# First attention of a two-layer cross-attention kernel: four batches unrolled into sixteen head groups, context keys projected once in the opening

## The chip, the core and the metric

The kernel runs on one core of a Trainium2 chip. The metric is the device time of one execution in microseconds (us); 1,729.63 us is the median of three runs of the kernel before (1,725.74 to 1,729.72). The engines are PE (TensorE; its weight loads stand as PEld), DVE (VectorE), ACT (ScalarE), POOL (GpSimd) and SP, which issues most transfers.

## What is computed

Two layers, each a cross attention and an MLP, on x of 4 x 512 tokens and a context of 4 x 64 tokens, 512 wide, 16 heads of 32. The change touches the attention of the first layer alone:

```python
x = layer_norm(hidden_states, ln1_w, ln1_b)
q = (x @ q_w + q_b)                      # 4 x 512 tokens, 16 heads of 32
k = (encoder_hidden_states @ k_w + k_b)  # 4 x 64 context tokens
v = (encoder_hidden_states @ v_w + v_b)
scores = jnp.einsum('bhqd,bhkd->bhqk', q, k) * scale
attn = jax.nn.softmax(jnp.where(mask, scores, mask_value), axis=-1)
out = jnp.einsum('bhqk,bhkd->bhqd', attn, v)
hidden = out @ cproj_w + cproj_b + residual
```

Then come this layer's MLP and the second layer, whose queries are the 512 tokens of a batch and whose keys are its 64 context tokens and these 512.

## The kernel before

All matrices are split into a high and a low part of 32-bit floats in a reduced form, and each product is three matmuls (high x high, high x low, low x high). A projection of 512 x 512 for 128 columns is therefore 4 x 3 = 12 matmuls of 128 x 512. ACT writes the high part from PSUM, DVE (`split_lo`, line 1378) the low part; the bank is free when DVE is done.

The first attention (`attention0` on each engine) goes through the four batches. A batch has four *groups* of four heads (G = 4; c is the group in the batch). PE's jobs in a batch are: **T0 to T3**, turning the normalised tokens (line 1855, four transposes each); **C**, turning the context tokens (1862); **K0, K1**, projecting them to keys (1873, 24 matmuls of 64 columns each); **V**, values (1883); **Q0 to Q3**, queries by group (1897); **scores** of a group (1913, and 1915 for the mask's row; 16 matmuls in two halves, banks 2 and 3); **turn** of the probabilities (1926, 8 transposes, banks 4 and 5); **out**, probabilities times values (1937, 6 matmuls, banks 6 and 7); and **P** (pO, O), the output projection by token tile (1948). T, C, K, V, Q and P share banks 0 and 1 in turn: a job can start when the job before the last has been evacuated (semaphore `pb0_free`).

Between scores and out a group goes through DVE (`less_max`: reduce 1454 and subtract 1457, twice), ACT (`exp`, 1044), DVE (`inv_sum`: reduce 1464 and reciprocal 1467), POOL (`probs`, the product, 881), PE (turn), ACT and DVE (`p_hi_`, 1051; `p_lo_`, 1378), PE (out).

The order on each engine is written out by hand. `batch(b, kind)` is built three times: FRONT for batch 0, BODY in a hardware loop for batches 1 and 2, and REAR for batch 3. A batch prepares the next: C, T0 to T3, K0 and K1 of batch b + 1 stand in PE's order between the groups of batch b, and P of batch b - 1 stands there too. On POOL, `spread` (870) copies the keys of the next batch into a block form by head; `residual` (890) adds a bias to the tokens that P is added to; in REAR, `mlp_group_weights` loads and splits the MLP's first weights (794, 798, 783, 787), two pieces behind each group's products. On DVE `norm0_stats` (1316) and `norm0_apply` (1328) normalise the next batch's tokens; `sqrt` on ACT (991) and a small `Exp` (1068) switch its function table and back.

Of the kernel before, what the change touches and what calls it, by code (L numbers as in the profile page):

```python
# [26 lines left out]
F32 = mybir.dt.float32  # L27
# [121 lines left out]
FIRST0 = ["C", "T0", "K0", "T1", "K1", "T2", "T3", "Q0", "Q1"]  # L149


def results0(first, last):

    p = (lambda *ts: []) if first else (lambda *ts: [f"pO{t}" for t in ts])
    n = (lambda *us: []) if last else (lambda *us: [f"n{u}" for u in us])
    out = ["Q2", "V"] + p(0) + ["Q3"]
    out += n("C") + p(1) + n("T0", "K0", "T1", "K1", "T2")
    out += p(2) + n("T3") + p(3) + n("Q0")
    out += n("Q1")
    return out + ([f"O{t}" for t in range(TT)] if last else [])  # L160


FRONT, BODY, REAR = "front", "body", "rear"
UNITS0 = {FRONT: results0(True, False), BODY: results0(False, False), REAR: results0(False, True)}
USES0 = len(UNITS0[BODY])
BEGIN0 = {FRONT: len(FIRST0), BODY: len(FIRST0) + len(UNITS0[FRONT]) - USES0}
BEGIN0[REAR] = BEGIN0[BODY]


def use0(u, kind=None):  # L170


    return FIRST0.index(u) if kind is None else BEGIN0[kind] + UNITS0[kind].index(u)


def since(b, per, n):


    return b * per + ((max(n, 0) if isinstance(b, int) and b == 0 else n) + ONE)
# [54 lines left out]
def program(nc, x, ctx, mask_bool, mask_int, w, x1, xm, x2, q_parts, k_parts, out):  # L234
# [4 lines left out]
    with es:  # L239
# [33 lines left out]
        def cut(arena, sizes):  # L273
# [36 lines left out]
        xT0_, cT0_, qg_, KB_, VB_, kk_, KM_, first_, PT_, aT_ = cut(RA, [  # L310
            2 * KT * S, 2 * KT * P, 2 * 2 * S, 2 * G * HG * C, 2 * G * PAIRS * P, 2 * G * C,
            B * HG * C, P, 2 * PAIRS * 2 * S, 2 * KT * S])
# [5 lines left out]
        kk = kk_.rearrange("p (h n) -> p h n", h=2)  # L318
        PT = PT_.rearrange("p (r a h n) -> p r a h n", r=2, a=PAIRS, h=2)
        aT = aT_.rearrange("p (h k n) -> p h k n", h=2, k=KT)  # L320
        tok0_, res0_, ex_, pn_, ctok0, kf, HM, mx_, sm_, rc_, wk_ = cut(FA, [
            TT * D, TT * D, 2 * S, 4 * S, D, G * C, HG, 16, 16, 16, KT * D])
        tok0 = tok0_.rearrange("p (t n) -> p t n", t=TT)
        res0 = res0_.rearrange("p (t n) -> p t n", t=TT)
        ex = ex_.rearrange("p (r n) -> p r n", r=2)
        pn = pn_.rearrange("p (r n) -> p r n", r=4)
# [63 lines left out]
        w0_kv = sem("w0_kv")  # L390
        w0_qo = sem("w0_qo")
# [41 lines left out]
        res_loaded = sem("res_loaded")  # L433
# [51 lines left out]
        def _(sp):  # L485
            def inputs0(nb):
                sp.dma_start(tok0, tokens(x)[:, ds(nb, 1), :, :]).then_inc(tok_loaded, 16)
                for i in range(2):
                    sp.dma_start(ctok0[i * C:(i + 1) * C, :], ctx[ds(nb, 1), :, :].rearrange("o c d -> (o c) d"))\
                        .then_inc(ctx_loaded, 16)  # L490
# [9 lines left out]
            inputs0(0)  # L500
            for name in order:
# [13 lines left out]
            sp.wait_ge(w0_kv, KT + ONE)  # L515
# [6 lines left out]
            def attention0():  # L522
                src, dst = tokens(x), tokens(x1)

                def residual(b, t):
                    sp.dma_start(res0[:, t:t + 1, :], src[:, ds(b, 1), t:t + 1, :]).then_inc(res_loaded, 16)

                def store(b, t):
                    sp.dma_start(dst[:, ds(b, 1), t:t + 1, :], res0[:, t:t + 1, :]).then_inc(stored, 16)

                def batch(b, kind):
                    if kind != REAR:

                        wait_apart(sp, (pb0_full, since(b, USES0, BEGIN0[kind] - 2)))
                        inputs0(b + 1)
                    for t in range(TT):
# [5 lines left out]
                        if kind == REAR and t == 0:  # L542

                            wait_apart(sp, (w0_qo, 2 * KT + ONE))
                            for q in range(4):
                                tokens_ahead(LAYERS[0], q)
# [8 lines left out]
                with sp.Fori(1, B - 1) as b:  # L555
                    batch(b, BODY)
# [1762 lines left out]
```

## Time and profile before

| what | value |
|---|---|
| median of three runs | 1,729.63 us |
| the profiled execution | 1,726.7 us |
| its span | 1,724.9 us |
| PE busy, share of the span | 1,580.2 us, 92% |
| DVE busy | 986.1 us, 57% |
| ACT busy | 692.6 us, 40% |
| POOL busy | 549.4 us, 32% |
| first attention, from the start of the span to the first matmul of the MLP | 317.8 us |

The profile is of one execution, which took 1,726.7 us; its span is what the trace covers. PE's busy share is high over the whole span, but matmuls are pipelined and the share is a mean over stages: the first attention is the stage in which PE waits most. A row of the timeline gives start, duration, engine, line, operation and tiles, and in brackets how long the engine had been idle before and what ended that. A row of a windows table gives busy time of each engine in a stretch, with TensorE's granted clock as a part of 2.4 GHz.

### The profile page before, as it was taken

To read this page: it belongs to the slowest core of one execution; us is meant where nothing else is said; L and a number is where in the kernel's file an instruction comes from. 1 tells how busy PE (TensorE), PEld (TensorE's weight loads), DVE (VectorE), ACT (ScalarE), POOL (GpSimd) and SP (SyncE) were. 2 spreads that over 40 slices of the span, in tenths; PEclk is the share of its full clock that TensorE was granted. 3 is DMA by queue.
4 is the path that set the end of the run, shared out by engine and by line. 5 is a ranking of instruction groups with operands and counts; after the bars stand their busy time and mean duration, and the time that the engine had idled before them with its cause. 6 is when DMAs were issued, how large, how long until landed. Compare 5 with 4: busy or idle time off the path is not lost.

```text
span 1724.9 us, 23381 instructions
## 1 busy us (share of the span) xinstructions
PE 1580.2 (92%) x7033; PEld 1209.8 (70%) x7033; DVE 986.1 (57%) x1629; ACT 692.6 (40%) x1275; POOL 549.4 (32%) x543
## 2 busy tenths in 40 slices
PE   4778787989999999799999999999987899999998
PEld 4667675767787878676666667666753677887886
DVE  4664656475333243377867886786888564333332
ACT  3443333332111111267837866783876341111110
POOL 3232235510404060534614543461476502122000
PEclk9888989999999999899999999999987999999999
DMA  5001104500101032632322422232231601000011
GB/s 184 7 31 44 55 31 140 213 19 13 37 3 46 0 110 76 207 102 85 115 83 87 128 70 99 85 122 77 97 94 43 214 13 34 16 24 25 0 49 49
DMA packets 60411, 126.19 MB, mean 73 GB/s; under 512 B 9989, under 2 KB 10378, under 8 KB 60322
## 3 DMA queue, kind: packets, MB, share of 16 engines
q1 hardware_dynamic: 53282, 102.13, 17.9%
q0 software_dynamic: 7040, 23.07, 4.3%
q8 instruction: 31, 0.51, 0.1%
q14 instruction: 58, 0.48, 0.1%
HBM read 90.25 MB, written 34.60 MB: 72 GB/s over the span
## 4 chain that ended last, share of the span: by engine, by line
PE 72%; DVE 13%; issue 6%; ACT 5%; DMA 3%; POOL 1%; SPq 0%; DVEq 0%; ACTq 0%; POOLq 0%
PE bank L2227 19%; PE bank L2239 19%; PE bank L2075 6%; DVE RA L1378 4%; PE bank L2111 3%; PE bank L2125 3%; PE bank L2088 3%; PE bank L2126 3%; PE bank L2134 3%; PE bank L2071 3%; PE bank L1873 2%; PE bank L1897 2%; PE bank L1948 2%; DMA RA<-rows_ 1%; DVE FA L1617 1%
## 5 line engine op out<-in xcount | busy, mean ns | idle before, releaser
L2239 PE MATMUL bank<-W,RA 128*128 128x512 f32 x1536 | 377.9, 397 | 7.0 <-DVE RA L1378 6.7
L2227 PE MATMUL bank<-RA,W 128*128 (+1 forms) x1536 | 374.8, 396 | 2.8 <-issue 2.3
L2239 PEld LDWEIGHTS bank<-W,RA 128*128 128x128 f32 x1536 | 286.2, 188 | 78.6 <-DVE RA L1378 11.4
L2227 PEld LDWEIGHTS bank<-RA,W 128*128 128x128 f32 x1536 | 286.9, 188 | 74.9 <-issue 6.0
L928 POOL TENSOR_TENSOR RA<-FA,RA 128x512 fp32r<-128x512 f32 (+1 forms) x160 | 224.2, 1406 | 316.3 <-ACT FA L1197 316.1
L1270 ACT ACTIVATE FA<-bank,cols 128x512 f32<-128x512 f32 x128 | 88.2, 689 | 541.3 <-PE bank L2227 541.2
L1772 DVE CAST RA<-FA 128x512 fp32r<-128x512 f32 x128 | 62.9, 492 | 354.5 <-ACT FA L1270 354.5
L1378 DVE TENSOR_TENSOR RA<-FA,RA 128x512 fp32r<-128x512 f32 (+1 forms) x292 | 241.0, 826 | 8.2 <-ACT RA L1017 2.1
L1196 ACT ACTIVATE RA<-bank 128x512 fp32r<-128x512 f32 (+1 forms) x320 | 191.3, 598 | 107.3 <-PE bank L2111 98.0
L1617 DVE TENSOR_REDUCE FA<-bank 128x1 f32<-128x512 f32 x256 | 172.9, 687 | 66.8 <-PE bank L2088 59.4
L1197 ACT ACTIVATE FA<-bank 128x512 f32<-128x512 f32 (+1 forms) x320 | 190.4, 595 | 0.0
L2111 PE MATMUL bank<-RA 98*128 98x512 f32 x320 | 142.9, 447 | 5.3 <-DMA RA<-rows_ 3.5
L2125 PE MATMUL bank<-RA 128*65 128x512 f32 x320 | 134.8, 421 | 9.9 <-DVE RA L1378 5.3
L2075 PE MATMUL bank<-RA,W 128*128 128x512 f32 (+1 forms) x576 | 137.3, 357 | 2.0 <-DVE RA L1378 1.7
L2126 PE MATMUL bank<-RA 128*65 128x512 f32 x320 | 131.7, 412 | 0.0
L1378 DVE TENSOR_TENSOR RA<-bank,RA 128x512 fp32r<-128x512 f32 (+1 forms) x124 | 82.8, 679 | 83.7 <-ACT RA L985 32.4
L2075 PEld LDWEIGHTS bank<-RA,W 128*128 128x128 f32 x576 | 97.4, 191 | 33.8 <-DVE FA L1602 5.7
L2088 PE MATMUL bank<-RA 97*128 97x512 f32 x256 | 105.5, 419 | 10.6 <-issue 6.2
L787 POOL TENSOR_TENSOR W<-raw,W 128x512 fp32r<-128x512 f32 (+1 forms) x88 | 110.9, 1260 | 7.3
L1807 DVE TENSOR_TENSOR FA<-bank,FA 128x512 f32 (+1 forms) x128 | 86.8, 690 | 38.4 <-PE bank L2239 37.8
L2111 PEld LDWEIGHTS bank<-RA 98*128 98x128 f32 x320 | 63.0, 197 | 44.0 <-ACT FA L1197 27.6
L783 POOL TENSOR_SCALAR W<-raw 128x512 fp32r<-128x512 f32 (+1 forms) x88 | 56.2, 639 | 110.7 <-PE bank L2239 51.8
(157 smaller groups left out, 1821.7 us busy)
## 6 DMA issues: line engine op xcount, KB each, us to landing
RA<-k_parts SPq DMA_DIRECT2D x96, 144.0 KB
FA<-after_layer SPq DMA_DIRECT2D x12, 1024.0 KB, 5.9
RA<-q_parts SPq DMA_DIRECT2D x96, 128.0 KB
k_parts<-FA SPq DMA_DIRECT2D x16, 576.0 KB, 3.0
after_att<-FA SPq DMA_DIRECT2D x32, 256.0 KB, 2.0
q_parts<-FA SPq DMA_DIRECT2D x16, 512.0 KB, 2.6
raw<-in_L_xattn_mlp_w_dram POOLq DMA_DIRECT2D x32, 256.0 KB, 3.4
RA<-after_att SPq DMA_DIRECT2D x10, 512.0 KB, 6.7
```

Source lines behind the costliest of these rows:

```text
L928: pool.tensor_tensor(pl[0:m, r, :], pf[0:m, r, :], ph[0:m, r, :].bitcast(F32), ALU.subtract).then_inc(p_lo_pool, 1)
L1196: act.activation(ph[0:m, r, :], src, ACT.Exp, scale=SCALE1)
L1197: act.activation(pf[0:m, r, :], src, ACT.Exp, scale=SCALE1).then_inc(p_exp, 1)
L1378: dve.tensor_tensor(dst, src, hi.bitcast(F32), ALU.subtract).then_inc(sem_, 1)
L1617: dve.tensor_reduce(nm_main[:, TT * j + t:TT * j + t + 1], bank[2 + i % 2][:, :], AX_X, ALU.max, negate=True).then_inc(mm_free, 1)
L2075: op = pe.matmul(dst[:, 0:m], W[:, "QK".index(kind[0]), a, k, c * P:(c + 1) * P], src[:, d, k, :], start=start, stop=stop)
L2088: pe.matmul(bank[2 + i % 2][:, :], QS[0:ROWMAX, c % 2, j, t * P:(t + 1) * P], KS[0:ROWMAX, c % 2, j, C:NK], start=True, stop=True).then_in ...
L2111: pe.matmul(bank[4 + n % 2][:, :], KS[0:ROWMAX + 1, c % 2, j, k0:k0 + P], QS[0:ROWMAX + 1, c % 2, j, :], start=True, stop=True).then_inc(s ...
L2125: pe.matmul(o, v, ph[:, n % PRING, :], start=(t == 0), stop=False)
L2126: pe.matmul(o, v, pl[:, n % PRING, :], start=False, stop=(t == TT)).then_inc(pv_step, 1)
L2227: op = pe.matmul(bank[FC1_BANK[i]][:, :], W[:, slot, a, k, i * P:(i + 1) * P], yT_[:, ds(b * (2 * KT * S) + (d * KT + k) * S, S)], start=( ...
L2239: op = pe.matmul(bank[4 + t][:, :], gs[:, a, i, t * P:(t + 1) * P], W[:, slot + 1, d, i, :], start=(i == 0 and a == 0 and d == 0), stop=(i ...
```

## The change

The hardware loop goes. The sixteen groups of all batches (`GROUPS = B * G`, group g = 4 b + c) are written out one after another by one function `group(g)` on each engine, and a table names the jobs of banks 0 and 1 that stand ahead of the turn of group g and between its turn and its out:

```diff
+HEAD0 = ["C0", "C1"] + [f"T0.{k}" for k in range(KT)] + ["K0", "K1", "Q0", "Q1"]
+def units0(g):
+    b, c = divmod(g, G)
+    first, last = b == 0, b == B - 1
+    if c == 0 and first:
+        plan = ["V0", f"Q{g + 2}"], []
+    elif c == 0:
+        plan = [f"Q{g + 2}"], [f"P{b - 1}.0"] if last else [f"P{b - 1}.0", f"P{b - 1}.1"]
+    elif c == 1 and last:
+        plan = [f"Q{g + 2}"], [f"P{b - 1}.1"]
+    elif c == 1:
+        plan = [f"Q{g + 2}", f"T{b + 1}.0"], ([] if first else [f"P{b - 1}.2"]) + [f"T{b + 1}.1"]
+    elif c == 2 and last:
+        plan = [], [f"P{b - 1}.2"]
+    elif c == 2:
+        plan = [f"T{b + 1}.2"] + ([] if first else [f"P{b - 1}.3"]) + [f"T{b + 1}.3"], [f"Q{g + 2}"]
+    elif last:
+        plan = [], [f"P{b - 1}.3"]
+    else:
+        plan = [f"Q{g + 2}"], [f"V{b + 1}"]
+    return plan
+TAIL0 = [f"P{B - 1}.{t}" for t in range(TT)]
```

On PE a group is now: the scores of group g + 1, the jobs ahead, the turn of group g, the jobs between, out of group g:

```diff
+                def group(g):
+                    before, between = units0(g)
+                    if g + 1 < GROUPS:
+                        scores(g + 1)
+                    for u in before:
+                        unit(u)
...
+                    turn(g)
+                    for u in between:
+                        unit(u)
+                    out_(g)
```

The contexts of all four batches come in one transfer, are turned in the opening (C0, C1: 16 transposes) and projected to keys there, with 256 columns in place of 64:

```diff
-                for c in (2 * i, 2 * i + 1):
+                    for i in range(2):
+                        c = 2 * m + i
...
-                                last = pe.matmul(dst[:, (c % 2) * C:(c % 2) * C + C],
-                                                 W[:, 1, a, k, c * P:(c + 1) * P], cT0[:, d, k, 0:C],
+                                last = pe.matmul(dst[:, i * B * C:(i + 1) * B * C],
+                                                 W[:, 1, a, k, c * P:(c + 1) * P], cT0[:, d, k, :],
```

Since V needs a batch's context twice side by side (128 columns), POOL copies it so (`double`) two groups ahead, behind `spread`. The low parts of the query weights are made by DVE and those of the value weights by POOL, where before it was the other way round. POOL's order:

```diff
+                def group(g, more):
+                    b, c = divmod(g, G)
+                    if c < 2 and b:
+                        residual(b - 1, (2 * c, 2 * c + 1))
+                    if c == 2 and b < B - 1:
+                        spread(b + 1)
+                        double(b + 1)
+                    if g + 1 < GROUPS:
+                        probs(g + 1)
+                    if b == B - 2 and c != 2 or b == B - 1 and c:
+                        next(more)
+                    if g == GROUPS - 1:
+                        residual(b, range(TT))
```

DVE's order in a group (ACT's follows it): reduce and subtract of group g + 1 first, p_lo of group g behind, the other jobs by c:

```diff
+                    if g + 1 < GROUPS:
+                        less_max(g + 1)
+                    if c == 0:
+                        if not first:
+                            o_lo_(g - 1)
+                        values(b)
+                    if g + 1 < GROUPS:
+                        inv_sum(g + 1)
+                    if c == 2 and not last:
+                        turned(b + 1, 2)
+                        if not first:
+                            projected(b - 1, 3)
+                        turned(b + 1, 3)
...
+                    if c in (0, 1) or (c == 3 and not last):
+                        q_lo(g + 2)
...
+                    p_lo_(g)
...
+                    if c == 0 and not last:
+                        norm0_apply(b + 1)
...
+                    if c == 3 and b + 2 < B:
+                        norm0_stats(b + 2)
```

The first MLP weights are loaded projection first, then fc, from group 8 on: the slots they go to are W[1] (keys, free after K1) and W[0] (queries). The attention output of the last batch is kept in W[2]. The residual's semaphore is one per token tile.

Three places of the order, before and after. PE, in the first batch before (bankN is PSUM bank N; L1862 is C, L1855 T, L1873 K, L1937 out):

```order
L1862 MATMUL bank0<-ident,FA 128x128 x4
L1855 MATMUL bank1<-ident,FA 128x128 x4
L1873 MATMUL bank0<-RA,W 128x64 x24
L1855 MATMUL bank1<-ident,FA 128x128 x4
L1873 MATMUL bank0<-RA,W 128x64 x24
L1855 MATMUL bank1<-ident,FA 128x128 x4
L1937 MATMUL bank7<-RA 128x512 x6
```

PE after, the opening (L1886 is C, L1878 T, L1898 K, L1922 Q):

```order
L1886 MATMUL bank0<-ident,raw 128x128 x4
L1886 MATMUL bank1<-ident,raw 128x128 x4
L2016 MATMUL bank7<-ident,FA 128x76
L1878 MATMUL bank0<-ident,FA 128x128 x4
L1878 MATMUL bank1<-ident,FA 128x128 x4
L1878 MATMUL bank0<-ident,FA 128x128 x4
L1878 MATMUL bank1<-ident,FA 128x128 x4
L1898 MATMUL bank0<-RA,W 128x256 x24
L1898 MATMUL bank1<-RA,W 128x256 x24
L1922 MATMUL bank0<-RA,W 128x512 x12
L1922 MATMUL bank1<-RA,W 128x512 x12
```

The two K of each batch left the place between a group's turn and its out, and stand once in the opening, behind all four T.

PE after, group 2 of a middle batch, behind its scores (L1933 is P, L1976 the turn, L1986 out):

```order
L1878 MATMUL bank1<-ident,FA 128x128 x4
L1933 MATMUL bank0<-W,RA 128x512 x12
L1878 MATMUL bank1<-ident,FA 128x128 x4
L1976 MATMUL bank4<-ident,FA 128x128 x4
L1976 MATMUL bank5<-ident,FA 128x128 x4
L1922 MATMUL bank0<-RA,W 128x512 x12
L1986 MATMUL bank6<-RA 128x512 x6
```

Its two T use the same bank 1, with one P in bank 0 between; the Q that follows needs all four T evacuated.

POOL before, in the last batch (L881 products, L794 and L798 weight transfers, L783 and L787 their split, L890 residual):

```order
L890 TENSOR_TENSOR FA<-FA,brow 128x512 x4
L881 TENSOR_TENSOR FA<-FA 128x512 x2
L794 DMA raw<-in_L_xattn_fc_w_dram 128x512
L798 DMA raw<-in_L_xattn_fc_w_dram 128x512
L783 TENSOR_SCALAR W<-raw 128x512
L787 TENSOR_TENSOR W<-raw,W 128x512
L798 DMA raw<-in_L_xattn_fc_w_dram 128x512
L783 TENSOR_SCALAR W<-raw 128x512
L787 TENSOR_TENSOR W<-raw,W 128x512
L881 TENSOR_TENSOR FA<-FA 128x512 x2
```

POOL after, from the third batch's first group on (L910 products, L919 residual, L809 and L813 transfers, L798 and L802 the split):

```order
L910 TENSOR_TENSOR FA<-FA 128x512 x4
L919 TENSOR_TENSOR FA<-FA,brow 128x512 x2
L910 TENSOR_TENSOR FA<-FA 128x512 x2
L809 DMA raw<-in_L_xattn_proj_w_dram 128x512
L813 DMA raw<-in_L_xattn_proj_w_dram 128x512
L798 TENSOR_SCALAR W<-raw 128x512
L802 TENSOR_TENSOR W<-raw,W 128x512
L919 TENSOR_TENSOR FA<-FA,brow 128x512 x2
L910 TENSOR_TENSOR FA<-FA 128x512 x2
```

The weights moved a batch earlier, one piece behind the products of a group in place of two, and the residual's four adds are two and two.

## Rows read from the trace of the kernel before

**Rows 1.** Windows: the opening and four batches; stretch, length, engines' busy (count), clock, DMA.

```profile
0.00:51.00 51.00, 25.68 (x110) 22.48 (x110) 23.05 (x50) 16.77 (x27) 13.66 (x27) 0.99 0.51 161
51.00:114.00 63.00, 48.53 (x249) 42.18 (x249) 40.23 (x79) 29.79 (x49) 19.92 (x23) 0.82 0.06 22
114.00:183.60 69.60, 58.60 (x296) 50.09 (x296) 40.44 (x78) 25.29 (x42) 17.66 (x21) 0.88 0.16 50
183.60:251.80 68.20, 57.28 (x297) 49.13 (x297) 40.42 (x78) 25.29 (x42) 17.71 (x20) 0.90 0.10 31
251.80:317.80 66.00, 52.76 (x252) 43.52 (x253) 37.63 (x68) 21.09 (x38) 36.74 (x41) 0.92 0.33 108
```

**Rows 2.** Windows: one stretch of the third batch; PE, PEld, DVE, ACT, POOL, clock.

```profile
212.00:226.00 14.00, 13.74 (x64) 13.05 (x65) 3.20 (x7) 3.12 (x5) 0.95 (x1) 0.55 0.12 37
```

**Rows 3.** Timeline: the two K units in that stretch.

```profile
212.26 4.31 PE L1873 MATMUL bank<-RA,W 128*128 128x64 f32 x24 [3.29 <-DVE FA L1484]
...
217.15 5.31 PE L1873 MATMUL bank<-RA,W 128*128 128x64 f32 x24
```

**Rows 4.** Timeline: PE without a gap at the full clock, and one token turn.

```profile
208.37 0.60 PE L1855 MATMUL bank<-ident,FA 128*128 128x128 f32 x4
...
263.01 2.96 PE L1897 MATMUL bank<-RA,W 128*128 128x512 f32 x12
...
265.81 1.55 PE L1937 MATMUL bank<-RA 128*128 128x512 f32 x6
...
267.19 1.04 PE L1926 MATMUL bank<-ident,FA 128*128 128x128 f32 x8
...
267.99 0.60 PE L1913 MATMUL bank<-RA 128*128 128x256 f32 x3
...
269.97 2.96 PE L1948 MATMUL bank<-W,RA 128*128 128x512 f32 x12
```

**Rows 5.** Timeline: a group's chain (first reduce, second exponential, product, last reciprocal), and its start.

```profile
138.74 0.68 DVE L1454 TENSOR_REDUCE FA<-bank 128x8 f32<-128x512 f32 x1
...
141.59 0.72 ACT L1044 ACTIVATE FA<-FA,anyk 128x512 f32<-128x512 f32 x1 [0.60 <-DVE FA L1457]
...
142.84 2.04 POOL L881 TENSOR_TENSOR FA<-FA 128x512 f32<-128x512 f32 x2 [21.52 <-DVE FA L1467]
...
143.07 0.20 DVE L1467 RECIPROCAL FA<-FA 128x8 f32<-128x8 f32 x1
...
241.98 0.62 PE L1913 MATMUL bank<-RA 128*128 128x256 f32 x3
...
243.23 0.69 DVE L1454 TENSOR_REDUCE FA<-bank 128x8 f32<-128x512 f32 x1 [1.78 <-PE bank L1915]
```

**Rows 6.** Lines of the third batch, ACT on a turned tile: busy us, mean ns, idle before.

```profile
L1003 ACT ACTIVATE bank<-bank,cols 128x512 f32<-128x512 f32 x4 | 3.0, 747 | 6.1 <-PE bank L1855 6.0
L1006 ACT ACTIVATE RA<-bank 128x512 fp32r<-128x512 f32 x4 | 2.4, 598 | 0.1
```

**Rows 7.** Timeline of the opening: POOL's weight split, the Q pair, the first V.

```profile
30.07 4.95 POOL L955 TENSOR_TENSOR W<-FA,W 128x512 fp32r<-128x512 f32 x4 [16.01 <-ACT W L1111]
...
37.45 8.24 PE L1897 MATMUL bank<-RA,W 128*128 128x512 f32 x24 [2.66 <-DVE RA L1378]
...
58.98 3.05 PE L1883 MATMUL bank<-W,RA 128*128 128x512 f32 x12
```

**Rows 8.** Timeline of the last batch: the turn that waits for POOL.

```profile
279.28 1.94 PE L1926 MATMUL bank<-ident,FA 128*128 128x128 f32 x8 [4.98 <-POOL FA L881]
```

**Rows 9.** Timeline: a normalisation alone, and one beside a split on POOL.

```profile
198.85 1.92 DVE L1328 TENSOR_SCALAR FA<-FA,mv,rstd 128x512 f32<-128x512 f32 x4
...
292.90 2.98 DVE L1366 TENSOR_SCALAR FA<-FA,mv,rstd 128x512 f32<-128x512 f32 x4 [0.16 <-DVE rstd L1355]
293.37 1.32 POOL L787 TENSOR_TENSOR W<-raw,W 128x512 fp32r<-128x512 f32 x1
```

**Rows 10.** Timeline: the first matmuls of the MLP.

```profile
317.80 5.82 PE L2227 MATMUL bank<-RA,W 128*128 128x512 f32 x24 [0.98 <-issue]
```

More of the change, by code:

```diff
@@ L146, with unit0, done @@
 BODIES1 = {False: results(False), True: results(True)}
[L149 to L179, printed above, removed]
+GROUPS = B * G
+HEAD0 = ["C0", "C1"] + [f"T0.{k}" for k in range(KT)] + ["K0", "K1", "Q0", "Q1"]
[20 more added lines that the diff above has]
+TAIL0 = [f"P{B - 1}.{t}" for t in range(TT)]
+ORDER0 = HEAD0 + [u for g in range(GROUPS) for part in units0(g) for u in part] + TAIL0
+TURNS0 = [u for u in ORDER0 if u[0] in "CT"]
+def unit0(u):
+    return ORDER0.index(u)
+def done(n):
+    return max(n, 0) + ONE
 def split_by_act(names):
@@ L486, in inputs0 @@
             def inputs0(nb):
[L487 to L490, printed above, removed]
+                sp.dma_start(tok0, tokens(x)[:, nb:nb + 1, :, :]).then_inc(tok_loaded, 16)
             def weights0(i):
@@ L553, in attention0 @@
-                sp.wait_ge(w0_qo, KT + ONE)
-                batch(0, FRONT)
-                with sp.Fori(1, B - 1) as b:
-                    batch(b, BODY)
-                batch(B - 1, REAR)
+                for t in range(TT):
+                    store(B - 1, t)
             def inputs1(nb):
@@ L839, in mlp_group_weights @@
                 slot = 2 * (g % 2)
[L840 to L841 removed]
+                first = g == 0 and L.index == 0
+                if first:
+                    pool.wait_ge(pb0_full, done(unit0("K1") + 1))
                 elif g == 0:
@@ L915, in attention0 @@
+                pool.wait_ge(consts, 4 + ONE)
+                double(0)
+                spread(0)
+                weights_lo(0)
+                pool.wait_ge(w0_vo, KT + ONE)
+                probs(0)
+                pool.wait_ge(brow_loaded, 16 + ONE)
                 more = mlp_group_weights(LAYERS[0], 0)
-                batch(B - 1, REAR, more)
+                for g in range(GROUPS):
+                    group(g, more)
+                    if g == 1:
+                        weights_lo(1)
@@ L1024, in values @@
+                def values(b):
+                    src = full(f"V{b}")
+                    act.wait_ge(o0_full, done(G * b))
                     for i in range(2):
@@ L1097, in batch @@
                         turned_mlp(LAYERS[0], 0, 0, 2)
                         turned_mlp(LAYERS[0], 0, 1, 3)
-                    p_hi_(b, 3)
-                    o_hi_(b, 2)
-                    if ahead:
-                        q_hi(b, "nQ1", kind, b + 1)
-                    else:
-                        o_hi_(b, 3)
+                    p_hi_(g)
+                    if c == 0 and first:
+                        sqrt(1)
+                    if c == 1 and not last:
+                        turned(b + 1, 1)
@@ L1105, in batch @@
+                    if c == 2 and not last:
+                        q_hi(g + 2)
+                    if c == 3:
+                        o_hi_(g - 1)
+                    if c == 3 and b + 2 < B:
+                        sqrt(b + 2)
+                    if c == 3 and last:
+                        o_hi_(g)
                         turned_mlp(LAYERS[0], 0, 2, 2)
@@ L1433, in values @@
+                def values(b):
+                    src = bank[unit0(f"V{b}") % 2]
+                    dve.wait_ge(v_hi, done(b + 1))
                     for i in range(2):
```

737 lines of the change are left out of this document (336 added, 401 removed).

## The prediction

> **What bounds the kernel now.** I read the table of stages first [rows 1]. The first attention fills the first 317.8 us of the span: an opening of 51.0, then 63.0, 69.6, 68.2 and 66.0 us for the four batches (each counted from the scores of its second head group; the last ends with the first matmul of the MLP, [rows 10]). In none of the four is any engine full: PE is busy for 48.5 to 58.6 us, VectorE for 37.6 to 40.4, ACT and POOL for less, and TensorE's granted clock is 0.82 to 0.92. So the stage is bound by PE together with what PE waits for. The finer window [rows 2] shows where the clock goes: from 212 to 226 us PE is busy 13.74 of 14.00 us at a granted 0.55, while VectorE has 3.20 us of work. That is the projection of the next batch's 64 context tokens to keys [rows 3]: a wait of 3.29 us, then 24 matmuls of 64 columns in 4.31 us and 24 more in 5.31. It yields little and the other engines have nothing to do beside it. The next view is a stretch in which PE runs without a gap [rows 4], for the price of each unit at the full clock; then the chain of one head group through VectorE, ACT and POOL [rows 5] and ACT's two passes over turned tokens [rows 6].
>
> **The keys.** Three batches lose 4.31 + 5.31 = 9.62 us of PE each and the wait of 3.29 ahead of it [rows 3], 12.9 us a batch. The opening keeps 48 matmuls, now of 256 columns. At the full clock they cost what the score matmuls of that width do (16 from 267.99 to 269.97, [rows 4]): 48 x 0.124 = 5.9 us; at the speed of the opening's Q pair, half the columns of 8.24 / 24 = 0.343 us [rows 7], 48 x 0.172 = 8.2. The two narrow K units of the opening cost about 10.6 at the 5.31 of [rows 3]. So four batches' keys cost no more there than one did.
>
> **The opening.** Added ahead of the first score: four more context transposes, and the turning of the last two token tiles with both weight casts now stands before Q. The split of V's weights goes from VectorE to POOL, where it costs what the query weights' split cost there, 4.95 us [rows 7], and stands ahead of the first probabilities and V; the query split goes the other way. V of the first batch started at 58.98. Going through the new order with these prices I get V done between 48 and 55, so the second group's scores stand at 43 to 50 in place of 51.0. If POOL's split is not covered by anything I get 54. I take **47**.
>
> **The sixteen groups.** At the full clock [rows 4]: 12 matmuls (Q, V or P) 2.80 us (263.01 to 265.81), the values product 1.38, the turning of probabilities 0.80, 16 scores 1.98, one token turn 0.60. A batch is 4 x (1.98 + 0.80 + 1.38) + 9 x 2.80 + 4 x 0.60 = 44.2 us of PE, the floor. To it come waits, by group of a middle batch (PE in order; S is the start of its scores):
> Group 0: scores, Q, turn, P, P, out = 12.6. The chain of the next group [rows 5] takes 4.53 us from its first reduction to its last reciprocal, 6.14 to the end of POOL's product. It starts 1.25 after S (241.98 to 243.23) and is done at about 7.4, long before its turn one group later. I add 0.9 (estimate) for ACT's square root, which now precedes the values' evacuation. 13.5.
> Group 1: scores, Q, T, turn, P, T, out = 11.0; 0.5 for banks 0 and 1. 11.5.
> Group 2: scores, T, P, T, turn, Q, out = 11.0. The second T needs the bank of the first. ACT turns that only after both exponentials (3.57 after the first reduction, [rows 5]) and needs 0.75 + 0.60 [rows 6], VectorE the 0.69 of its other passes over 512 columns [rows 5]. T ends at S + 2.6, but the bank is free at 1.25 + 3.57 + 1.35 + 0.9 = S + 7.1, and PE is there at S + 5.4: 1.7 us lost. Q waits for the second T's evacuation in the same way, 1.7 more. 14.4.
> Group 3: scores, Q, turn, V, out = 9.8; 0.7 for VectorE's p_lo. 10.5.
> Middle batches: **49.9** each, against 69.6 and 68.2 [rows 1]. The first has no P, 33.0 us of PE at the floor; but it normalises the second batch's tokens between two groups, where VectorE and ACT take turns for about 7 us ahead of the next group's reductions (group 1 becomes 14.8), and its T wait on each other with no P between (group 2, 13.2); with 12.5 and 9.9 for the others 50.4, against 63.0. The last has groups of 11.1, 10.1 and 10.2, then 7.3 for norm, turn and evacuation, one P and out of 4.2, 11.2 for the four P of its tail and 0.2: 54.3, against 66.0. These two are estimates by the same steps, good to 4 us each. Sum 204.5.
>
> **The clock.** The order leaves waits of 2 to 4 us beside short transposes in group 2 and in the first batch. A stretch at half clock costs what it adds to PE's work. I allow 5 us for the first batch, 2.5 for each middle one, 2 for the last: **12**. Ends: 0, and the first rival.
>
> **POOL and VectorE side by side.** VectorE's normalisation took 1.92 us with POOL idle, and 2.98 while POOL's weight split (1.32) ran [rows 9]. It now stands where POOL adds a residual for the batch before, in two batches: 2 x 1.06 = **2** us. The Trainium skill (SBUF — State Buffer, Who interferes with whom) calls the port pair that VectorE and GpSimd share an exclusive lock; by it the loser would wait for a whole instruction each time, at POOL's 1.3 us for an add some 1.3 for each of four instructions and so 10 us in two batches. The row shows 1.06 for all four, and I go by the row.
>
> **Edits at nothing.** POOL's MLP weights: before, two units with the first transfer stood between two pairs of products, and PE waited 4.98 us [rows 8]. Now one unit follows the products of each of six groups, in the shadow of a group of 10 us or more; without that cover each costs up to 5. Token loads and stores of SP are now a group or more ahead of their use. The four residual adds of the last batch wait tile by tile; PE's four P cover the two weight units behind them. Spreading (and the new doubling of V's columns) on POOL is done before the products that follow, 8 us after the scores, where the turn comes a group later. From the first MLP matmul on, 1,407.1 us of the span, nothing changes but the order of one weight group.
>
> **Sum.** 47 + 204.5 + 12 + 2 = 265.5 in place of 317.8, so 52 us less. The profiled execution is 1726.7 us (span 1724.9 and 1.8 around it), which makes 1674.4; the median of the runs is 2.9 higher, at 1729.63, so the median goes to about **1677**.
>
> **Rivals.**
> A, half clock: group 2 of each batch, with its waits beside transposes, drops TensorE to 1.2 GHz and stays there through the group, as the window of [rows 2] did. Its 11.0 us of PE double, 3.4 of it inside waits that are there anyway: 7.6 a batch, 30 in four, in place of the 12 allowed; with a group more in the first batch and in the last, some 34: 22 + 1677 = about **1699**. For: 0.55 granted in [rows 2], with transposes among the work. Against: the slow window was mostly matmuls of 64 columns, which are gone. The Trainium skill (TensorE: Matmul & The Clock Gate, Part 4: PE-mode transpose) says transposes don't count as PE-busy as matmuls do, which would favour A; no row here has transposes alone for long.
> B, no waits: the floor of 44.2 a batch holds, the clock stays up, the opening ends at 43: 2 x 5.7 for the middle batches, half of the clock's 12 and 4 in the opening, 21 less, while the first and the last batch keep the waits of their norms: **1656**. For: 13.74 of 14.00 busy is possible where units follow each other [rows 2]. Against: two banks for all projections.
> C, slower: the loop through a group isn't overlapped. If turn, out and the next group's scores waited for each other, each group would cost 1.25 + 6.14 and, after it, 0.80 + 2.7 + 1.38 for turn, evacuation and out, 5.6 for Q and P and 1.5 for Q's evacuation: 19.4. Sixteen are 310, with the opening and 15 of tail 372 in place of 317.8: **1784**. It decides as soon as a group needs over (317.8 - 47 - 15) / 16 = 16.0 us. Against: the next group's scores stand ahead of the turn in PE's order, and the probabilities are ready a group ahead.
> D, nothing: the attention ends earlier, but the MLP waits for weights, tokens or stores as long: **1728**. Against: PE's own four P end last today, and one weight unit in each of six groups is earlier than today's order.
>
> **How the numbers follow.** What a measurement of this kernel can tell from no change is about 0.3%, 5 us. Forecast (a saving of 40 to 64 us) 0.62, A 0.18, B 0.12, C 0.04, D 0.04. A's own spread reaches 1708, B's 1650. The range 1655 to 1702 takes the forecast, most of A and half of B: 0.80. Faster: forecast, A and B, 0.92; slower: C and a little of the rest, 0.05; same: 0.03.
>
> **What would show it.** The first MLP matmul at about 265 us in place of 317.8; the second group's scores at 43 to 50; groups of 10 to 14 us repeating every four; no window near 0.55 with PE full; PE's waits in group 2 ended by VectorE's T evacuation. I am wrong if groups last 16 us or more, if the clock of the stage stays under 0.9, or if POOL ends PE's waits in the last two batches.

## The result and the profile after

The changed kernel takes 1652.3 us (median of 4 runs, 1650.8 to 1655.1), the kernel before beside it 1729.6. The ratio is 0.9557 (95% interval 0.9535 to 0.9579): 77 us less. The forecast was 52 less, 1677, with a range from 1655. The direction was right, the size was not, and the time fell 2.7 us outside the range, near the rival "no waits" (1656). The profiled execution has a span of 1649.1 us.

The table of stages comes first. The batches are cut as in [rows 1], at the scores of each batch's second head group; the last row ends with the first matmul of the MLP. Columns: stretch, length, busy time of PE, PEld, VectorE, ACT and POOL (with counts), clock, DMA share, GB/s.

```profile
0.00:42.50 42.50, 21.41 (x113) 18.38 (x114) 24.00 (x52) 18.49 (x33) 12.67 (x27) 1.00 0.60 194
42.50:95.70 53.20, 40.93 (x209) 33.89 (x209) 39.58 (x77) 27.49 (x46) 26.74 (x29) 0.90 0.06 20
95.70:143.80 48.10, 44.85 (x246) 37.40 (x245) 39.43 (x74) 23.65 (x40) 18.94 (x22) 1.00 0.21 66
143.80:191.90 48.10, 44.84 (x246) 37.36 (x245) 37.00 (x71) 22.38 (x39) 24.83 (x31) 1.00 0.29 88
191.90:247.10 55.20, 48.15 (x242) 39.68 (x240) 38.01 (x68) 21.22 (x39) 28.51 (x30) 0.94 0.27 91
```

In the middle batches PE is busy 44.85 of 48.10 us, where it was 58.60 of 69.6 [rows 1], and the granted clock is 1.00 where it was 0.88. The MLP's first matmul stands at 247.07 in place of 317.80 [rows 10]: 70.7 of the 75.8 us by which the span got shorter lie in the first attention, 8.5 of them in the opening. The other 5.1 lie behind it, in code that the change doesn't touch (1402.0 us in place of 1407.1).

| us | forecast | measured |
| --- | --- | --- |
| second group's scores | 47 | 42.5 |
| first batch, with clock | 50.4 + 5 | 53.2 |
| second and third, each | 49.9 + 2.5 | 48.1 |
| last, with clock | 54.3 + 2 | 55.2 |
| POOL beside VectorE | 2 | no effect on a group's length |
| first matmul of the MLP | 265.5 | 247.1 |
| from there to the end of the span | 1407.1 | 1402.0 |

The timeline of PE says why. Each row: start, length, engine, line, tiles, count, and in brackets the wait before it and what ended it. L1898 are the keys, L1922 Q, L1963 scores, L1910 V, L1878 a token turn, L1986 the values product, L1860 the MLP's token turns, L2218 the MLP.

```profile
26.57 7.37 PE L1898 MATMUL bank<-RA,W 128*128 128x256 f32 x48 [2.32 <-DVE RA L1406]
33.78 5.76 PE L1922 MATMUL bank<-RA,W 128*128 128x512 f32 x24
...
42.52 0.59 PE L1963 MATMUL bank<-RA 128*128 128x256 f32 x3 [1.07 <-DVE FA L1485]
...
45.90 3.07 PE L1910 MATMUL bank<-W,RA 128*128 128x512 f32 x12 [0.94 <-POOL W L986]
...
68.06 2.90 PE L1986 MATMUL bank<-RA 128*128 128x512 f32 x6 [1.58 <-issue]
...
78.79 5.49 PE L1922 MATMUL bank<-RA,W 128*128 128x512 f32 x12 [4.15 <-DVE RA L1406]
...
126.44 0.66 PE L1878 MATMUL bank<-ident,FA 128*128 128x128 f32 x4 [1.39 <-DVE RA L1406]
...
129.29 3.07 PE L1922 MATMUL bank<-RA,W 128*128 128x512 f32 x12 [1.33 <-DVE RA L1406]
...
222.37 2.90 PE L1986 MATMUL bank<-RA 128*128 128x512 f32 x6 [4.19 <-issue]
225.06 1.91 PE L1860 MATMUL bank<-ident,FA 128*128 128x128 f32 x8
```

The keys and the Q pair of the opening run on without a gap. In the middle batches the only waits over 0.4 us are the two of group 2, 1.39 and 1.33 us, where the forecast put them. Half clock shows in three places: a values product of 2.90 us (1.53 elsewhere), a Q of 5.49 (2.97 elsewhere) and the stretch from 222.37. The granted clock is 0.52 from 68.0 to 71.0 us, 0.50 from 78.7 to 84.3 and 0.51 from 222.3 to 228.0. All three come behind a wait; ahead of the first, of 1.58 us, stands another of 2.70, with one token turn between them.

### The profile page after: what moved, and what is told of

The parts are those of the page before. It is cut to its first block, busy times and chain, and to the rows that moved or that the text cites. A ratio compares the mean times of both kernels' runs of the same rounds, so it can differ in the third digit from the quotient of the medians.

```text
span 1649.1 us, 22737 instructions
## 1 busy us (share of the span) xinstructions
PE 1530.2 (93%) x6881; PEld 1162.4 (70%) x6881; DVE 986.2 (60%) x1619; ACT 687.0 (42%) x1273; POOL 556.0 (34%) x551
## 4 chain that ended last, share of the span: by engine, by line
PE 76%; DVE 10%; issue 6%; ACT 4%; DMA 2%; SPq 1%; POOL 0%; ACTq 0%; DVEq 0%; POOLq 0%
PE bank L2230 20%; PE bank L2218 20%; PE bank L2066 6%; DVE RA L1406 4%; PE bank L2102 4%; PE bank L2116 3%; PE bank L2079 3%; PE bank L2117 3%; PE bank L2125 3%; PE bank L2062 3%; PE bank L1922 3%; PE bank L1933 2%; DMA RA<-rows_ 1%; PE bank L1986 1%; PE bank L1963 1%
## 5 line engine op out<-in xcount | busy, mean ns | idle before, releaser
L2218 PE MATMUL bank<-RA,W 128*128 (+1 forms) x1536 | 374.7, 396 | 2.8 <-issue 2.3
L2218 PEld LDWEIGHTS bank<-RA,W 128*128 128x128 f32 x1536 | 286.9, 188 | 74.9 <-issue 6.0
L1406 DVE TENSOR_TENSOR RA<-FA,RA 128x512 fp32r<-128x512 f32 x288 | 243.0, 844 | 5.8 <-ACT FA L1225 1.1
L2116 PE MATMUL bank<-RA 128*65 128x512 f32 x320 | 132.9, 415 | 8.7 <-DVE RA L1406 5.4
L2117 PE MATMUL bank<-RA 128*65 128x512 f32 x320 | 130.0, 406 | 0.0
L802 POOL TENSOR_TENSOR W<-raw,W 128x512 fp32r<-128x512 f32 (+1 forms) x88 | 111.9, 1272 | 7.3
L798 POOL TENSOR_SCALAR W<-raw 128x512 fp32r<-128x512 f32 (+1 forms) x88 | 55.9, 635 | 105.2 <-PE bank L2230 52.0
```

The costliest lines, as they stand in the source:

```text
L1406: dve.tensor_tensor(dst, src, hi.bitcast(F32), ALU.subtract).then_inc(sem_, 1)
L2116: pe.matmul(o, v, ph[:, n % PRING, :], start=(t == 0), stop=False)
L2117: pe.matmul(o, v, pl[:, n % PRING, :], start=False, stop=(t == TT)).then_inc(pv_step, 1)
L2218: op = pe.matmul(bank[FC1_BANK[i]][:, :], W[:, slot, a, k, i * P:(i + 1) * P], yT_[:, ds(b * (2 * KT * S) + (d * KT + k) * S, S)], start=( ...
```

## The experiments

Three things were open: why the middle batches keep the full clock, how much of the saving belongs to the keys and how much to the new order, and whether the waits that are left are worth what the prediction's way of counting says. "Attention" is the time of the MLP's first matmul, which the clock of later stages doesn't touch: 317.8 us before, 247.1 after. Two theories run through the expectations: by W (waits) the granted clock falls behind long waits of PE, by N (narrow) the matmuls of 64 columns pull it down themselves.

**Width or density.** Both runs add matmuls to the changed kernel in one place, ahead of the Q product of group 2 in three batches; `n, m` is 48, 64 in one and 36, 512 in the other.

```diff
+                    if g and g % G == 0:
+                        for j in range(n):
+                            pe.matmul(dst[:, 0:m], W[:, 0, j % 2, j % KT, c * P:(c + 1) * P],
+                                      xT0[:, 0, j % KT, 0:m], start=True, stop=True)
```

> The changed kernel with 48 matmuls of 64 columns put back in each of the first three batches, on PE ahead of the Q product of their third head group; their results are overwritten. Theory W (half clock follows waits of PE of some 4 us, the narrow matmuls have no part in it): each batch grows by 48 weight loads at the full clock, 48 x 0.187 = 9.0 us, 27 in three, to about 1679; the granted clock of the second and third batch stays at 1.00. Theory N (the narrow matmuls themselves pull the clock down): they run at half clock, 48 x 0.338 = 16 us, and what stands behind them for some 6 us too, so 19 to 22 a batch, about 1712; granted clock of these batches 0.85 to 0.9.

> The changed kernel with 36 matmuls of 512 columns in the place where the run before has 48 of 64. Theory W and theory N alike: 36 x 0.233 = 8.4 us a batch at the full clock, 25 in three, about 1677, granted clock of the second and third batch 1.00. If this run too lost clock, the density of work on PE would be the cause, not its width or its waits.

Measured: 1690.8 us (narrow) and 1681.0 (wide); attention 276.3 and 271.3. Group 2 of the second batch lasts 24.35 and 22.61 us in place of 14.20, so 10.15 and 8.4 more. Timeline of the narrow run (the added matmuls, and Q behind them):

```profile
138.86 8.96 PE L1922 MATMUL bank<-RA,W 128*128 128x64 f32 x48 [1.32 <-DVE RA L1406]
147.62 4.47 PE L1926 MATMUL bank<-RA,W 128*128 128x512 f32 x12
```

Its window, with the columns of the table of stages:

```profile
138.80:152.00 13.20, 13.14 (x61) 12.24 (x62) 2.51 (x5) 1.41 (x3) 0.45 (x1) 0.61 0.30 95
```

Timeline and window of the wide run:

```profile
137.32 8.68 PE L1922 MATMUL bank<-RA,W 128*128 128x512 f32 x36 [1.32 <-DVE RA L1406]
145.84 2.96 PE L1926 MATMUL bank<-RA,W 128*128 128x512 f32 x12
```

```profile
137.30:150.40 13.10, 12.87 (x55) 10.08 (x55) 3.23 (x5) 2.07 (x4) 0.44 (x1) 1.00 0.27 94
```

PE is full in both, and the wait ahead is the same. With 64 columns the granted clock of the stretch is 0.61, with 512 it is 1.00. So theory N is right on the mechanism: the narrow matmuls took the clock down, and dense wide ones didn't. On the price both theories are wrong. The narrow matmuls, cut at the place where the clock fell, by the timeline and in two windows:

```profile
138.86 1.75 PE L1922 MATMUL bank<-RA,W 128*128 128x64 f32 x14 [1.32 <-DVE RA L1406]
...
140.58 7.02 PE L1922 MATMUL bank<-RA,W 128*128 128x64 f32 x32
```

```profile
138.86:140.40 1.54, 1.54 (x14) 1.54 (x14) 1.54 (x3) 1.35 (x3) 0.39 (x1) 1.00 1.11 294
140.60:147.60 7.00, 7.00 (x35) 7.00 (x35) 0.71 (x2) 0.00 (x0) 0.00 (x0) 0.50 0.28 105
```

At a granted 1.00, 14 of them took 1.75 us, at 0.50 the next 32 took 7.02: in the trace 0.112 and 0.213 us from one start to the next. The mean of 0.187 over all 48 is the price at neither clock. At the full clock 48 would take 5.4 us; the other 4.8 of the 10.15 are the clock's: 3.3 in the narrow matmuls (33 of them, 0.10 more each) and 1.5 in the Q behind them (4.47 in place of 2.97). I had put 0.187 for the full clock and 0.338 for half, so theory W came near the total by luck.

**Waits.** PE is held behind the scores of two groups until POOL has finished four operations on a spare tile: copies in the short hold, additions in the long one.

```diff
+                    if g in (5, 9):
+                        pool.wait_ge(s0_full, done(2 * g + 4))
+                        for j in range(4):
+                            last = pool.tensor_tensor(wk_[:, j * D:(j + 1) * D], brow[:, :], brow[:, :], ALU.add)
+                        last.then_inc(paused, 1)
...
+                    if g in (5, 9):
+                        pe.wait_ge(paused, done((5, 9).index(g) + 1))
```

> The changed kernel with PE held up behind the scores in the second head group of the second and third batch, until POOL has done four copies of 512 elements (some 2.5 us, with both signals about 2.9). Theory W: 2 x 2.9 = 6 us at most, about 1657, granted clock of both batches 1.00. Theory N: the same.

> The same hold, twice as long: four additions of 512 elements on POOL (5.1 us, with both signals about 5.5). Theory W: 2 x 5.5 = 11 us and behind each a stretch at half clock of some 6 us, which costs about 3: 17 us, about 1669, with a window near 0.5 behind each hold. Theory N: 11 us, about 1663, granted clock 1.00 throughout.

Measured: 1661.6 and 1669.5 us; attention 251.5 and 260.3, 4.4 and 13.2 more. Q behind the short hold, timeline and window:

```profile
112.30 3.07 PE L1928 MATMUL bank<-RA,W 128*128 128x512 f32 x12 [2.51 <-POOL FA L927]
```

```profile
112.20:115.40 3.20, 3.10 (x14) 2.51 (x15) 1.05 (x3) 0.16 (x1) 3.20 (x4) 1.00 0.10 38
```

Q behind both long holds, and the window of the first:

```profile
115.66 4.60 PE L1928 MATMUL bank<-RA,W 128*128 128x512 f32 x12 [4.16 <-POOL FA L927]
...
169.68 5.23 PE L1928 MATMUL bank<-RA,W 128*128 128x512 f32 x12 [4.17 <-POOL FA L927]
```

```profile
115.60:120.20 4.60, 4.54 (x14) 3.55 (x14) 0.00 (x0) 0.00 (x0) 4.48 (x5) 0.63 0.00 0
```

Behind a wait of 2.51 us the clock stays at 1.00 and the group grows by 2.75. Behind 4.16 and 4.17 it falls, Q takes 4.60 and 5.23 in place of 2.97, and the groups grow by 5.94 and 6.58. So W holds too for these holds, with a price of 1.6 to 2.3 us a fall, less than my 3. The two theories don't exclude each other: the kernel before had narrow matmuls and long waits in every batch, the changed one has neither in the middle.

The length of a wait does not decide alone, though. In the first batch of the run with the long hold, ahead of its edit, a values product ran at half clock behind 1.80 us (1.53 is its time at the full clock):

```profile
68.77 2.90 PE L1992 MATMUL bank<-RA 128*128 128x512 f32 x6 [1.80 <-issue]
```

In the run with all three edits below, a Q kept the full clock behind 2.16:

```profile
71.10 3.06 PE L1942 MATMUL bank<-RA,W 128*128 128x512 f32 x12 [2.16 <-DVE RA L1418]
```

What decides between them stays open.

**The keys alone.** The old order of groups, with 4 of 48 key matmuls in each later batch.

```diff
...
+                        steps = [(k, a, d) for k in range(KT) for a, d in HL][:1 if pre else 3 * KT]
...
```

> The kernel before, with 4 of the 48 narrow key matmuls of each later batch (one a chunk in place of twelve; the keys of three batches are wrong by that, the rest is as it was). It tells how much of the saving belongs to the keys alone, with the old order of groups. Theory W+N (the runs with 48 narrow and 36 wide matmuls: narrow ones cost 0.187 each and take the clock down for what stands near them): 44 x 0.187 = 8.2 us a batch and some 2 to 5 for the clock, 31 to 40 in three, about 1689 to 1698. Rival (the half clock of these batches comes from their waits of 3.3 us and more, which stay): 25 us, about 1705, with the granted clock of the middle batches still near 0.9.

Measured: 1717.8 us, ratio 0.9912 (0.9886 to 0.9938), attention 303.3. That is 14.5 us less in attention, where even the lower theory gave 25; a middle group that held the keys lasts 17.6 in place of 24.06, 6.5 less each. PE in that group (L1873 keys, L1855 token turns, L1936 values product):

```profile
142.56 0.41 PE L1873 MATMUL bank<-RA,W 128*128 128x64 f32 x2 [3.29 <-DVE FA L1484]
...
143.57 0.39 PE L1873 MATMUL bank<-RA,W 128*128 128x64 f32 x2
146.01 1.12 PE L1855 MATMUL bank<-ident,FA 128*128 128x128 f32 x4 [2.05 <-DVE RA L1378]
146.78 2.91 PE L1936 MATMUL bank<-RA 128*128 128x512 f32 x6
```

The wait of 3.29 us [rows 3] is still there, since it belongs to P's evacuation. Where the matmuls were, PE now waits 2.05 for the turned tokens, and then runs at half clock all the same (2.91 for a values product; the granted clock is 0.50 from 146 to 150 us). The keys had covered a wait. By this run the other 56 us of the 70.7 come with the new order and the opening. The share depends on the order in which one counts: put back into the new order, the narrow keys cost 29.3 us of attention (276.3 in place of 247.1).

**The waits that are left.** Three edits of the changed kernel, one place each, then all together. The first reorders group 2, and on ACT and VectorE the evacuations that belong to it:

```diff
-        plan = [f"T{b + 1}.2"] + ([] if first else [f"P{b - 1}.3"]) + [f"T{b + 1}.3"], [f"Q{g + 2}"]
+        plan = [f"T{b + 1}.2", f"T{b + 1}.3"], ([] if first else [f"P{b - 1}.3"]) + [f"Q{g + 2}"]
...
+                    if c == 2 and not last:
+                        turned(b + 1, 2)
+                        turned(b + 1, 3)
                     if g + 1 < GROUPS:
                         exp(g + 1)
```

> The changed kernel with the third head group of the first three batches in another order: both token turns one behind the other on PE, evacuated by ScalarE ahead of the exponentials and by VectorE ahead of the sums, then the turn of the probabilities, P and Q. If the two waits of that group (1.39 and 1.33 us in the middle batches, for VectorE's evacuation of turned tokens) are the price that the prediction gave them, the group goes from 14.2 to about 11.7 us, the first batch's from 15.1 to 12.6: 7.5 us in three, about 1645. Rival (ScalarE and VectorE then come late with the exponentials and PE waits for the probabilities in the next group): 1650 to 1653.

Measured: 1644.7 us, attention 238.8, 8.3 less. Group 2 takes 12.2 us in place of 14.2, in the first batch 11.74 in place of 15.09. The waits of 1.39 and 1.33 us that the prediction had priced were on the path. The second edit is in the last two groups:

```diff
                     if c == 2 and last:
                         o_hi_(g - 1)
+                        p_hi_(g)
...
-                        turn_mlp(LAYERS[0], 0, 0, 2)
-                        turn_mlp(LAYERS[0], 0, 1, 3)
+                        for u in between:
+                            unit(u)
+                        between = []
                     turn(g)
+                    if g == GROUPS - 1:
+                        turn_mlp(LAYERS[0], 0, 0, 2)
+                        turn_mlp(LAYERS[0], 0, 1, 3)
```

> The changed kernel with another order in the last two groups: the turned probabilities are evacuated ahead of the exponentials, the square root and the sums, P of the batch before stands ahead of the last turn, and the MLP's token turns behind it. PE's wait of 4.19 us and the half clock behind it should go: from the last scores to the MLP's first matmul some 27 us in place of 34.6, about 1645. Rival (VectorE's normalisation ends this stretch whatever PE does): 1650 or more.

Measured: 1646.9 us, attention 242.4, 4.7 less in place of 7. From the last scores to the MLP there are 29.9 us in place of 34.6: the wait of 4.19 became 1.22 and the half clock behind it is gone, but the next wait, 1.36 for the last probabilities, stays behind VectorE's normalisation. The intervals of these two ratios, 0.9475 to 0.9560 and 0.9468 to 0.9549, overlap that of the changed kernel, so what each gives is read from the attention of one profile. The third edit is in the first batch (shown is VectorE's part in the opening):

```diff
...
                 keys(1)
+                norm0_some(1, 0, 2)
                 q_lo(0)
+                norm0_some(1, 2, 4)
                 q_lo(1)
...
```

> The changed kernel with only the first batch's edit: the statistics of the second batch's tokens in VectorE's gaps of the opening, their square root behind the first exponentials, and probabilities evacuated ahead of Q and of turned tokens in the first two groups. Theory W: the first batch's groups 0 and 1 lose the waits of 2.82 and 2.70 + 1.58 us and the half clock behind them, some 6 us, about 1646; group 2 keeps its wait of 4.15. Rival (the statistics delay the opening's own chain by as much): 1651.

Measured: 1649.4 us (interval of the ratio 0.9492 to 0.9570, so not to be told from the changed kernel by its time), attention 240.4, 6.7 less. The groups gained what was expected; the stages behind ran 1410.4 us in place of 1402.0, which hid it. And all three:

> Both of these, and in the first batch the statistics of the second batch's tokens in the opening, with their square root behind the first exponentials, and probabilities evacuated ahead of Q and of turned tokens in the first two groups. Theory W: with no wait of PE over 3 us left, no stretch of the first attention falls to half clock: 7.5 and 7 as above and some 6 more in the first batch, 20 in all, about 1632, granted clock of the stage 0.99 or more. Rival (the gains of one place are taken back at the next bound, VectorE's 35 to 40 us a batch): 1640 or more.

Measured: 1637.1 us (1634.8 to 1638.0), ratio to the kernel before 0.9455 (0.9426 to 0.9484), which lies clear of the changed kernel's. Attention 228.4, 18.6 less than in the changed kernel. It is faster than the kernel before and than the changed one. Its stages:

```profile
41.70:85.80 44.10, 36.92 (x208) 30.98 (x209) 37.14 (x70) 27.92 (x47) 27.12 (x29) 1.00 0.08 25
85.80:131.90 46.10, 44.75 (x245) 37.43 (x244) 39.44 (x74) 23.53 (x40) 18.94 (x22) 1.00 0.21 69
131.90:178.00 46.10, 44.77 (x246) 37.41 (x244) 37.02 (x71) 22.24 (x39) 24.79 (x31) 1.00 0.30 92
178.00:228.40 50.40, 45.79 (x241) 37.39 (x239) 37.75 (x68) 21.48 (x39) 28.28 (x30) 1.00 0.30 100
```

No stretch has half clock any more, and a middle batch has 1.9 us left above the floor of 44.2. The median is 5 above the 1632 that I gave: 1.4 of it in the attention, 2.6 in the stages behind, the rest between the profiled execution and the median.

**The early scores.** The next group's scores go behind the turn of the probabilities, in groups 0, 1 and 3 of the middle batches.

```diff
-                    if g + 1 < GROUPS:
+                    if g + 1 < GROUPS and g not in (4, 5, 7, 8, 9, 11):
                         scores(g + 1)
...
                     turn(g)
+                    if g in (4, 5, 7, 8, 9, 11):
+                        scores(g + 1)
```

> The changed kernel with the next group's scores behind the turn of the probabilities in place of ahead of Q, in groups 0, 1 and 3 of the second and third batch: it asks how much the early scores are worth, on which the prediction's third rival hung. By the steps of the prediction (chain of 1.25 + 3.57 us to the second exponential, then 1.7 for both evacuations of the probabilities, beside PE's own work): group 0 unchanged at 12.8, group 1 from 11.2 to 13.6, group 3 from 9.8 to 11.5, 8 us in two batches, about 1660. If the loop then ran one unit behind the other, as in the third rival, these groups would last 19 us each: 48 us more, about 1700.

Measured: 1683.3 us, attention 280.0: 33.0 more, between my 8 and the rival's 48. PE in the first two such groups, where L1933 is P:

```profile
104.89 8.29 PE L1933 MATMUL bank<-W,RA 128*128 128x512 f32 x24 [3.53 <-DVE RA L1465]
...
124.86 5.46 PE L1933 MATMUL bank<-W,RA 128*128 128x512 f32 x12 [4.30 <-DVE RA L1474]
```

I had looked at the chain to the values product. The wait that came is another: VectorE evacuates V (L1465) and Q (L1474) only behind the next group's reductions. The two evacuations that end these waits:

```profile
103.76 0.98 DVE L1465 TENSOR_TENSOR RA<-bank,RA 64x128 fp32r<-64x128 f32 x4
...
124.02 0.70 DVE L1474 SCALAR_TENSOR_TENSOR RA<-bank,cols,RA 128x512 fp32r<-128x512 f32 x1
```

So P waits 3.5 to 4.3 us for its bank, and then runs at half clock (12 matmuls in 5.46 us in place of 3.05). The loop is not serial, but the early scores are worth 16.5 us a batch, because what VectorE does for these banks is queued behind the reductions.

## Why the prediction was wrong

**Right:** the place and most of its mechanism. The first attention carries the gain; the 1.7 and 1.7 us of group 2 were measured as 1.39 and 1.33, ended by VectorE's evacuation, and the reordering showed that they were on the path; group 2 lasted 14.2 for 14.4, the repeating pattern came (12.8, 11.2, 14.2, 9.8), and POOL's weights hid. The stretch of 13.74 us busy out of 14.00 at a clock of 0.55 [rows 2] can come from narrow matmuls alone (0.61 in the narrow run), but with the keys taken out the clock fell there all the same.

**Wrong: the additions for what could not be seen, nearly all on one side.** Four terms make the 18.4 us by which the MLP came earlier than forecast.

- The clock: 12 allowed, 6.7 measured. Behind the waits of 1.58, 4.15 and 4.19 us it cost 1.4 + 2.5 in the first batch and 1.4 + 0.9 + 0.5 in the last (values product 2.90 for 1.53, Q 5.49 for 2.97, then 2.90, 1.91 for 1.03 and 1.59 for 1.04). The 5 for the middle batches weren't there: the waits of 1.39 and 1.33 us there didn't take the clock down, nor did one of 2.51 in the short hold.
- The groups: 0.9, 0.5 and 0.7 added per group for ACT's square root, banks and p_lo. Measured were 0.2, 0.2 and 0.05 over PE's own 12.6, 11.0 and 9.8. With smaller errors in the first and last batch that makes 6.6. In the first batch errors of both signs cancelled: group 0 lasted 14.4 us for 12.5, with a wait of 2.82 ahead of its values product that the sum didn't have, while groups 1 and 2, without the clock, lasted 12.4 for 14.8 and 12.6 for 13.2.
- The opening: 47 for 42.5. I took the Q pair at the 8.24 us of [rows 7]; it ran in 5.76, at the full clock, which is 2.5 of the 4.5. The keys took 7.37, inside the bounds of 5.9 and 8.2. Where the other 2 us went was not traced.
- POOL beside VectorE: the size was right and the place was not. The token normalisations in the second and the third batch, and the MLP's in the last:

```profile
105.75 2.80 DVE L1356 TENSOR_SCALAR FA<-FA,mv,rstd 128x512 f32<-128x512 f32 x4
...
153.85 1.92 DVE L1356 TENSOR_SCALAR FA<-FA,mv,rstd 128x512 f32<-128x512 f32 x4
...
223.09 3.76 DVE L1394 TENSOR_SCALAR FA<-FA,mv,rstd 128x512 f32<-128x512 f32 x4
```

One of the two middle batches lost 0.88 us to POOL, the other nothing, and their first groups lasted 12.79 and 12.84: the loss was not on the path. The Trainium skill's rule that the pair is locked for whole instructions (SBUF — State Buffer, Who interferes with whom), by which I had put 10 us beside my 2, gave a sum that no batch shows.

The forecast missed by 25 us in all: these 18.4, 5.1 behind the MLP's first matmul, and 1.5 in the step from the profiled execution to the median (2.9 before, 1.4 after). Without the 5.1 the time would have stood inside the range.

**The keys were explained wrongly, without harm to the sum.** I wrote that three batches lose 12.9 us each to them. Taken out of the old order they gave 6.5 a middle batch, put back into the new order they cost 10.15. The forecast survived this because it was built up from the floor and not as a difference.

**The rivals.** A (half clock through group 2) did not happen in the middle batches: their group 2, with two token turns of four transposes and waits of 1.4 us among them, kept 1.00. In the first batch the clock fell in that group, behind the wait of 4.15, and cost 2.5 us where A had 7.6. So the rule that transposes don't count as PE-busy (the Trainium skill, TensorE: Matmul & The Clock Gate, Part 4: PE-mode transpose) had no cost in the middle batches; no run isolates it. B (1656) came closest, in part by luck. Its floor did not come: the middle batches last 48.1 us and not 44.2, so of the 11.4 that it took off there 3.6 came. Its 4 for the opening (4.5) and 6 for the clock (5.3) did; the rest is made up by terms that it didn't have, 3.0 in the first and last batch, 2 of POOL and 5.1 behind the MLP. I had given it 0.12 because two banks serve all projections, and they do make PE wait, in the middle batches only in group 2. C's condition, a group of 16 us, is not reached; with the scores moved, the distance between two of them reaches 19.2 and 17.4 us in two groups of four.

**The rest of the span.** "Nothing changes" from the MLP on was right for the code and off by 5 us for the time. In the twelve profiles of this study, that part takes 1402.0 to 1412.3 us without an order that the edits would explain. The largest part is in the second attention, whose granted clock wanders. Its window in the kernel before, and in the changed one:

```profile
695.20:1345.20 650.00, 602.13 (x2665) 419.82 (x2663) 487.83 (x756) 429.73 (x855) 290.52 (x236) 0.95 0.31 100
```

```profile
625.30:1267.10 641.80, 594.36 (x2666) 413.24 (x2664) 486.57 (x756) 428.91 (x855) 290.70 (x236) 0.97 0.32 102
```

The same work takes 8.2 us less at 0.97 than at 0.95; the MLPs on both sides of it take 0.8 and 2.3 more. What sets where its clock falls stays open. A forecast to 5 us can't be had from one profile here; a range has to take this in.

## What to carry to other kernels

When an order is unrolled into one pipeline, count PE's own work per group and add only the waits that can be derived from a named bank or engine; general allowances, nearly all added on one side, made most of this error. Before pricing matmuls that the profile shows at half clock, ask what waits behind them, since removing them may only uncover a wait, and look where inside their row the clock fell: here a narrow one cost 0.112 us ahead of that place and 0.213 behind it, and the mean hid both. An engine that empties the banks sets PE's order as much as the data do, so look at what stands ahead of each evacuation in its queue.

## What the hardware showed beyond that

The opening of the kernel before has rows that the granted clock doesn't explain. One token turn (four transposes) and 24 narrow key matmuls there:

```profile
26.94 1.11 PE L1855 MATMUL bank<-ident,FA 128*128 128x128 f32 x4
27.70 5.31 PE L1873 MATMUL bank<-RA,W 128*128 128x64 f32 x24
```

The turn takes 1.11 us where 0.60 is the price at the full clock [rows 4], and 24 narrow ones take 5.31 as in the stretch at 0.55 [rows 3], yet the granted clock reads 0.99 for the whole opening [rows 1]. By these durations PE ran at the lower of its two levels (1.2 GHz) there, and the record doesn't show it. The narrow matmuls of that opening, from 21.8 to 32.8 us, show no rise (5.30 and 5.31 us for 24). In the changed kernel the pace rises inside the keys of 256 columns:

```profile
26.57 3.51 PE L1898 MATMUL bank<-RA,W 128*128 128x256 f32 x15 [2.32 <-DVE RA L1406]
...
30.16 3.78 PE L1898 MATMUL bank<-RA,W 128*128 128x256 f32 x31
```

The first 15 took 3.51 us, 31 of those behind them 3.78. The Q pair right behind took 5.76; in the kernel before it took 8.24 [rows 7], behind the narrow matmuls, eight transposes and a wait of 2.66. Whether these 2.5 us come with the wide keys or with the missing wait, no run separates. The durations of known units, not the column, are what shows them.

A wait can also lie where the clock falls in one execution and not in the next. The first values product waits as long in the changed kernel and in the run with the long hold, whose edit comes only later:

```profile
55.47 1.62 PE L1986 MATMUL bank<-RA 128*128 128x512 f32 x6 [2.82 <-issue]
```

```profile
55.65 2.90 PE L1992 MATMUL bank<-RA 128*128 128x512 f32 x6 [2.84 <-issue]
```

In the profiles of the changed kernel, the wide run and the run with the new tail the clock stayed behind this wait; it fell in those of the narrow run, the reordered group 2, the late scores and both holds (in the short hold only behind the product, with the scores). That may be one source of the few us by which runs of one kernel differ, though there is only one profile of each. In the version with all three edits, where this wait is 2.18, the clock stayed.
